# Top-k attention stream: two banks for transposes in turn, a split down projection, single-head products in the first batch

### What is the reference?

```python
def _topk_cross_attn(h, ctx, w_q, b_q, w_kv, b_kv, w_co, b_co):
    q = (h @ w_q + b_q).reshape(B, L, H, D)            # H = 16 heads, D = 16
    kv = (ctx @ w_kv + b_kv).reshape(B, Lc, 2, H, D)
    k, v = (kv[:, :, 0], kv[:, :, 1])
    scores = jnp.einsum('bqhd,bkhd->bhqk', q, k) / jnp.sqrt(jnp.float32(D))
    top_s, top_i = jax.lax.top_k(scores, TOPK)         # TOPK = 16
    attn = jax.nn.softmax(top_s, axis=-1)
    ...
    o = jnp.einsum('bhqk,bhqkd->bqhd', attn, vg).reshape(B, L, C)
    return o @ w_co + b_co

def _swiglu(h, w_m1, b_m1, w_m2, b_m2):
    u = h @ w_m1 + b_m1                                # HID = 1024
    a, b = (u[..., :HID], u[..., HID:])
    return jax.nn.silu(a) * b @ w_m2 + b_m2

h = _ln(x) * (1 + sc_mca) + sh_mca
h = _topk_cross_attn(h, context, w_q, b_q, w_kv, b_kv, w_co, b_co)
x = x + h * g_mca
h = _ln(x) * (1 + sc_mlp) + sh_mlp
h = _swiglu(h, w_m1, b_m1, w_m2, b_m2)
x = x + h * g_mlp
```

### What was edited?

Transposes of tiles and of token groups now share two banks, T[0] and A[1], taken in turn in the order in which PE comes to them; a bank is waited for by who used it two turns earlier. ACT copies a tile's transposes one step later than PE makes them (BACK = 4, LAG = 3). In the first 64 tiles the product with the values is made for one head at a time, every step, and not for four heads every fourth step. The down projection's first halves (hidden blocks 0 to 3) of tokens 0 and 1 wait for 4 hidden blocks alone, and the second halves are put later. GpSimd's `(e + 1) * g` becomes `e * g + g`. Several fillers move by one or two places.

```diff
+SINGLE = TILES
+BACK = 4
+DOWN_AT = {53: (0, 0), 54: (1, 0), 55: (0, 1), 56: (1, 1), 58: (2, 0), 59: (2, 1), 60: (3, 0), 61: (3, 1)}
+ADD_AT = {56: 0, 57: 1, 60: 2, 62: 3}
...
+        turns = []
+        for i in range(B * TILES + 32):
+            if 0 <= i - LAG < B * TILES:
+                turns.append(("tile", i - LAG))
+            if i >= 24 and (i - 24) % 16 == 0 and (i - 24) // 16 < B * G:
+                turns.append(("group", (i - 24) // 16))
+        turn_of = {u: n for n, u in enumerate(turns)}
+        TB = [T[0], A[1]]
+
+        def turn_bank(kind, i):
+            return TB[turn_of[kind, i] % 2]
...
         def up_at(n):
-            return 27 + (2 * n + 1) * 3 // 4
+            return 28 + (2 * n + 1) * 3 // 4
...
                     e = curve[:, j % 2, :]
                     pool.wait_ge(up_raw.handle, up_raw.at(L, f, j + 1))
                     pool.sem_inc(passed, 1)
-                    step.did(pool.tensor_scalar(e, e, 1.0, None, ALU.add))
-                    step.wait()
                     step.did(pool.tensor_tensor(e, e, gate_in[:, j % 2, :], ALU.mult))
                     step.wait()
+                    step.did(pool.tensor_tensor(e, e, gate_in[:, j % 2, :], ALU.add))
+                    step.wait()
                     pool.tensor_tensor(hid[:, j, :], ups[j % 2], e, ALU.mult).then_inc(hid_ready.handle, 1)
...
-                    act.activation(hT[:, j % 8, :], T[0][:, :], ACT.Copy).then_inc(pT_act.handle, 1)
+                    act.activation(hT[:, j % 8, :], turn_bank("tile", j)[:, :], ACT.Copy).then_inc(pT_act.handle, 1)
...
-                    if 0 <= i - LAG < B * TILES:
-                        turned(i - LAG)
+                    if 0 <= i - BACK < B * TILES:
+                        turned(i - BACK)
...
+                def bank_free(kind, i):
+                    n = turn_of[kind, i]
+                    if n >= 2:
+                        what, last = turns[n - 2]
+                        r = pT_act if what == "tile" else tok_ready
+                        pe.wait_ge(r.handle, r.before(L, last + 1))
+
                 def transposes(j):
                     pe.wait_ge(pn_ready.handle, pn_ready.before(L, j + 1))
-                    if j:
-                        pe.wait_ge(pT_act.handle, pT_act.before(L, j))
+                    bank_free("tile", j)
+                    bank = turn_bank("tile", j)
...
+                def product(p, g, t, r, k):
+                    m = NT * g + t
+                    return mm(O[rows(r), t * P:(t + 1) * P], vzs[p % 2][:, k, head(G * (g % 4) + r), :], hT[:, (G * m + r) % 8, k * P:(k + 1) * P],
+                              start=k == 0, stop=k == NT - 1)
...
+                def one_product(j):
+                    p, g, t, r = j // TILES, j // 16, j % 16 // G, j % G
+                    pe.wait_ge(pT_act.handle, pT_act.before(L, j + 1))
...
+                    for k in range(NT):
+                        x = product(p, g, t, r, k)
+                    if r == G - 1:
+                        x.then_inc(pv_done.handle, 1)
...
                 def down(f, t, part):
-                    if part == 0:
-                        if t == 0:
-                            pe.wait_ge(hid_ready.handle, hid_ready.at(L, f, NH))
-                        if t >= 2:
-                            pe.wait_ge(ffn_read.handle, ffn_read.at(L, f, t - 1))
+                    if t == 0 and part == 0:
+                        pe.wait_ge(sil_ready.handle, sil_ready.at(L, f, NH))
+                        pe.wait_ge(up_raw.handle, up_raw.at(L, f, NH))
+                        pe.wait_ge(hid_ready.handle, hid_ready.at(L, f, 4))
+                    if t == 0 and part:
+                        pe.wait_ge(hid_ready.handle, hid_ready.at(L, f, NH))
+                    if t >= 2 and part == 0:
+                        pe.wait_ge(ffn_read.handle, ffn_read.at(L, f, t - 1))
...
-                        if 52 <= c < 60:
-                            down(p - 1, (c - 52) // 2, c % 2)
+                        if c in DOWN_AT:
+                            down(p - 1, *DOWN_AT[c])
...
-                    if i >= 8 and i % G == 0 and (i - 8) // G < B * 16:
-                        products((i - 8) // G)
-                    if i >= 22 and (i - 22) % 16 == 0 and (i - 22) // 16 < B * G:
-                        tokens((i - 22) // 16)
+                    if 0 <= i - 6 < SINGLE:
+                        one_product(i - 6)
+                    if i >= 9 and i % G == 1 and SINGLE // G <= (i - 9) // G < B * 16:
+                        products((i - 9) // G)
+                    if i >= 24 and (i - 24) % 16 == 0 and (i - 24) // 16 < B * G:
+                        tokens((i - 24) // 16)
```

More of the change, by code:

```diff
@@ L612, in gated @@
                     pool.sem_inc(passed, 1)
-                    step.did(pool.tensor_scalar(e, e, 1.0, None, ALU.add))
-                    step.wait()
                     step.did(pool.tensor_tensor(e, e, gate_in[:, j % 2, :], ALU.mult))
                     step.wait()
+                    step.did(pool.tensor_tensor(e, e, gate_in[:, j % 2, :], ALU.add))
+                    step.wait()
                     pool.tensor_tensor(hid[:, j, :], ups[j % 2], e, ALU.mult).then_inc(hid_ready.handle, 1)
-                for i in range(-TILES - 4, (B + 1) * TILES):
+                for i in range(-TILES - 6, (B + 1) * TILES):
                     p, c = i // TILES, i % TILES
-                    if c == 22 and p >= 1:
+                    if c == 23 and p >= 1:
                         rstd_at(L, ffn_ln(p - 1))
-                    if c == 60 and 0 <= p + 2 < B:
+                    if c == 59 and 0 <= p + 2 < B:
                         rstd_at(L, query_ln(p + 2))
@@ L633, in top_layer @@
                             gated(p - 1, j)
-                    if c == 62 and p >= 1:
+                    if c == 63 and p >= 1:
                         b = p - 1
@@ L971, in filler @@
                             attended(p - 1)
-                        if c == 26:
+                        if c == 27:
                             ln_out(ffn_ln(p - 1), p - 1, 2)
@@ L995, in top_layer @@
                         second_exponentials(i)
-                    if i >= 20 and (i - 20) % 16 == 0 and (i - 20) // 16 < B * G:
-                        sums_out((i - 20) // 16)
+                    if i >= 22 and (i - 22) % 16 == 0 and (i - 22) // 16 < B * G:
+                        sums_out((i - 22) // 16)
             def router_layer(b):
@@ L1508, in scores @@
                     mm(S[i % NS][:, :], q[rows(r), g, t * P:(t + 1) * P], k[rows(r), g // 2, :], start=True, stop=True).then_inc(scores_ready.handle, 1)
+                def bank_free(kind, i):
[4 more added lines that the diff above has]
+                        pe.wait_ge(r.handle, r.before(L, last + 1))
                 def transposes(j):
                     pe.wait_ge(pn_ready.handle, pn_ready.before(L, j + 1))
-                    if j:
-                        pe.wait_ge(pT_act.handle, pT_act.before(L, j))
+                    bank_free("tile", j)
+                    bank = turn_bank("tile", j)
                     for k in range(NT):
-                        x = pe.transpose(T[0][:, k * P:(k + 1) * P], pn[:, j % 3, k * P:(k + 1) * P], ident[:, :])
+                        x = pe.transpose(bank[:, k * P:(k + 1) * P], pn[:, j % 3, k * P:(k + 1) * P], ident[:, :])
                     x.then_inc(pT_psum.handle, 1)
+                def product(p, g, t, r, k):
+                    m = NT * g + t
+                    return mm(O[rows(r), t * P:(t + 1) * P], vzs[p % 2][:, k, head(G * (g % 4) + r), :], hT[:, (G * m + r) % 8, k * P:(k + 1) * P],
+                              start=k == 0, stop=k == NT - 1)
                 def products(m):
@@ L1526, in products @@
                         for r in range(G):
-                            x = mm(O[rows(r), t * P:(t + 1) * P], vzs[p % 2][:, k, head(G * (g % 4) + r), :], hT[:, (G * m + r) % 8, k * P:(k + 1) * P],
-                                   start=k == 0, stop=k == NT - 1)
+                            x = product(p, g, t, r, k)
                     x.then_inc(pv_done.handle, 1)
+                def one_product(j):
+                    p, g, t, r = j // TILES, j // 16, j % 16 // G, j % G
+                    pe.wait_ge(pT_act.handle, pT_act.before(L, j + 1))
+                    if j % 16 == 0 and g:
+                        pe.wait_ge(ou_ready.handle, ou_ready.before(L, g))
+                    if j % TILES == 0:
+                        pe.wait_ge(v_ready.handle, v_ready.before(L, 2 * p + 2))
+                    for k in range(NT):
+                        x = product(p, g, t, r, k)
+                    if r == G - 1:
+                        x.then_inc(pv_done.handle, 1)
                 def tokens(g):
                     pe.wait_ge(ou_ready.handle, ou_ready.before(L, g + 1))
-                    if g:
-                        pe.wait_ge(tok_ready.handle, tok_ready.before(L, g))
```

(31 more changed lines are left out.)

### Where does the old version spend its time?

One profiled execution on the slowest core, in us unless ns is written; L12 is line 12 of the kernel. 1 busy time (PEld: TensorE's weight loads), 2 busy tenths in 40 slices (PEclk: granted clock), 3 DMA queues, 4 the chain that ended last, 5 costly groups with the idle time before them and its releaser, 6 DMA issues.

```text
span 3846.4 us, 44953 instructions
## 1 busy us (share of the span) xinstructions
PE 3421.2 (89%) x16432; PEld 1750.3 (46%) x16432; DVE 2031.8 (53%) x4482; ACT 1584.8 (41%) x2671; POOL 616.9 (16%) x550
## 2 busy tenths in 40 slices
PE   7899898998899998999988998788789999999996
PEld 4333444333555555444344334466564444444444
DVE  3555454562121222466544664144447899898982
ACT  1444444443211121344544444122225567566562
POOL 1000000000000000000000000000003346455464
PEclk8999999998899998899999999787777589888798
DMA  2000000000100001000000000200000000000000
GB/s 91 6 6 1 1 1 6 1 1 30 76 1 5 5 8 72 0 6 6 1 1 1 6 1 1 101 1 0 0 0 12 1 6 1 6 1 6 1 1 11
DMA packets 11417, 46.55 MB, mean 12 GB/s; under 512 B 1376, under 2 KB 5728, under 8 KB 9568
## 3 DMA queue, kind: packets, MB, share of 16 engines
q1 hardware_dynamic: 10656, 42.00, 3.0%
q0 software_dynamic: 576, 2.10, 0.2%
HBM read 42.00 MB, written 2.10 MB: 11 GB/s over the span
## 4 chain that ended last, share of the span: by engine, by line
PE 70%; DVE 11%; ACT 8%; POOL 5%; issue 5%; DMA 1%; another core or an unknown queue 0%; DVEq 0%; SPq 0%; POOLq 0%; ACTq 0%
PE S L1179 13%; PE O L1193 6%; PE A L1697 5%; PE S L1508 4%; ACT pT L739 3%; PE A L1156 3%; PE T L1707 3%; PE S L1431 2%; PE S L1156 2%; PE T L1515 2%; PE T L1290 2%; PE T L1234 2%; DVE tmp L2086 2%; PE T L1280 2%; DVE tmp L2104 2%
## 5 line engine op out<-in xcount | busy, mean ns | idle before, releaser
L739 ACT ACTIVATE pT<-S 128x512 f32<-128x512 f32 x1024 | 558.1, 596 | 921.7 <-PE S L1179 920.6
L1898 DVE TENSOR_REDUCE negmax<-S 128x1 f32<-128x512 f32 x512 | 353.3, 690 | 720.1 <-PE A L1156 569.4
L598 POOL TENSOR_TENSOR pn<-probs 128x512 f32<-128x512 f32 x256 | 325.0, 1273 | 411.1 <-ACT probs L917 404.8
L1179 PE MATMUL S<-W 32*128 32x512 f32 x1024 | 347.2, 659 | 48.9 <-ACT pT L739 47.4
L1179 PE MATMUL S<-stk 32*128 32x512 f32 x1024 | 345.6, 645 | 46.5 <-ACT pT L739 44.8
L1898 DVE TENSOR_REDUCE negmax<-A 128x1 f32<-128x512 f32 x512 | 348.2, 680 | 0.0
L1156 PE MATMUL S<-stk 32*128 32x512 f32 x512 | 306.0, 679 | 12.7 <-DVE negmax L1898 5.5
L1156 PE MATMUL A<-stk 32*128 32x512 f32 x512 | 306.0, 679 | 0.0
L1156 PE MATMUL S<-W 32*128 32x512 f32 x512 | 293.0, 652 | 5.3 <-issue 4.1
L1156 PE MATMUL A<-W 32*128 32x512 f32 x512 | 293.8, 654 | 0.0
L1515 PEld LDWEIGHTS T<-ident,pn 128*128 128x128 f32 x1024 | 128.5, 162 | 247.9 <-issue 170.5
(11 more groups left out here) (355 smaller groups left out, 5985.1 us busy)
## 6 DMA issues: line engine op xcount, KB each, us to landing
W<-in_w SPq DMA_DIRECT2D x4, 2048.0 KB, 12.9
cx<-in_ctxT SPq DMA_DIRECT2D x12, 512.0 KB, 3.7
W<-in_w SPq DMA_DIRECT2D x1, 4358.0 KB, 14.4
W<-in_w SPq DMA_DIRECT2D x1, 3328.0 KB, 16.5
stk<-in_pw SPq DMA_DIRECT2D x2, 1536.0 KB, 6.6
W<-in_w SPq DMA_DIRECT2D x1, 3072.0 KB, 15.0
stk<-in_pw SPq DMA_DIRECT2D x1, 2304.0 KB, 9.0
x_all<-in_x SPq DMA_DIRECT2D x4, 512.0 KB, 14.7
```

The costliest lines, as they stand in the source:

```text
L598: pool.tensor_tensor(pn[:, i % 3, :], probs[:, i % 2, :], probs2[:, i % 2, :], ALU.subtract).then_inc(pn_ready.handle, 1)
L739: act.activation(hT[:, i % 8, :], S[i % 2][:, :], ACT.Exp, scale=QSC).then_inc(exp_ready.handle, 1)
L1179: mm(S[i % 2][:, :], k[rows(r), g, t * P:(t + 1) * P], q[rows(r), g, :], start=True, stop=True).then_inc(second_psum.handle, 1)
L1898: dve.tensor_reduce(negmax[:, gg % 2, t, row:row + 1], F[i % 2][:, :], AX.X, ALU.max, negate=True).then_inc(max_ready.handle, 1)
```

### How fast was the old version?

| what | before |
|---|---|
| median of 3 runs (lowest to highest) | 3857.26 us (3850.78 to 3860.19) |
| the profiled execution's own time | 3848.22 us |
| its span | 3846.4 us |
| PE busy in the span | 3421.2 us (89%) |
| DVE / ACT / POOL busy | 2031.8 / 1584.8 / 616.9 us |
| first and last `MAX8 top<-S` of the stream | 2907.0 and 3756.7 us |
| one tile on DVE where it never waits, first maximum to first maximum | 3233.75 to 3236.39 us |
| POOL L598 waiting for ACT L917 in the stream | 404.8 us |
| ACT L924 (copy of the transposes) waiting for PE L1515 | 179.2 us |

### What was expected?

VectorE was taken to bound the last layer's attention stream at about 2.64 us a tile undisturbed, against 3.3 on average. Gains of 12 + 7 + 12 + 4 = 35 us off 3857 gave 3822 us, between 3795 and 3850.

### What happened to the run time?

The edit cost 0.58% of the run time.

| what | before | after |
|---|---|---|
| median (lowest to highest), 7 runs each | 3854.94 us (3850.70 to 3860.19) | 3878.17 us (3865.82 to 3892.05) |
| the profiled execution's span | 3846.4 us | 3873.2 us |
| first and last `MAX8 top<-S` of the stream | 2907.0, 3756.7 us | 2906.2, 3784.3 us |
| PE busy | 3421.2 us | 3439.7 us |

The ratio is 1.0058, 95% interval 1.0039 to 1.0076: the kernel became slower by about 23 us, where 35 us off were forecast. Up to the stream's first maximum the two profiled executions are within 1 us of each other, and from the last maximum to the end they take 89.7 and 88.9 us. The loss of the profiled execution arises between the two: 849.7 us before, 878.1 us after.

A forecast was written before the change was run, and what follows sets the result against it.

The forecast's parts named there:

- The bank and copy step: Attention stream: second bank and later copies take waits out of ScalarE's queue, perhaps 2 us a batch, 4 us in all.
- The single-head step: First batch: added single-head matmuls should hold the full clock, giving back about 12 us of some 200.
- The estimate of 0.85 us: Product with the values: one head alone estimated at 0.85 us, growing a tile from about 2.0 to 2.5 us.
- the lump of 12 us: First batch: about 12 us given back by single-head products, after allowing for the fillers and a slow start.
- The GpSimd step: Gated stretches: a 1.27 us operation replaces one of 1.49, saving 0.22 us on 32 blocks, 7 us.
- The down-projection step: Down projection: starting on the first four hidden blocks, the rest later, returns about 4 us a batch, 12 us.
- The way to the slower side: First batch: clock stays low, single-head products cost 1.2 us more on 64 tiles, about 3911 us; chance of slower 0.10.

### Why was the prediction wrong?

The change was forecast to take 35 us off and added about 23 us (ratio 1.0058, 1.0039 to 1.0076). The main cause is that ACT copies a tile's transposes out of their bank one step later, while tiles and token groups take two banks in turn. With nothing but that copy put back to the step of the transposes, the kernel took 3855.80 us and not 3878.17 us. With the late copy kept, but caught up in the two steps of each sixteen in which a group takes a bank, it took 3847.48 us. The second cause, smaller, is the product with the values made for one head at a time in the first batch: with four heads at a time there, and nothing else put back, the kernel took 3864.96 us. With both put back it took 3846.24 us, 8 us less than before, so the rest of the change, taken together, is no cause of the loss.

(Places are tile numbers within a batch of 64; step 3 and step 4 say how many steps after a tile's exponentials ACT copies its transposes; PE makes them at step 3.)

**The bank and copy step, forecast as 4 us of gain, failed outright.** The prediction saw that ACT would no longer wait for PE in its queue, and this wait did fall from 179.2 to 36.7 us. But ACT's wait for VectorE ahead of its next exponential rose from 68.8 to 153.9 us, so more than half of it only moved. And the prediction did not ask when a bank comes free once a token group stands between two tiles. A group turn in the order of two banks makes the distance from a tile to the next user of its bank one step shorter. With the copy at step 4, that user and the copy fall into the same step, and the copy stands behind an exponential that waits for GpSimd. In batch 4 PE stood still 3.15 us at place 40, the granted clock fell to its lower level for part of what followed (0.85 over the 34.0 us, against 1.00 in the 24.6 us of before), and the eight tiles there lost 8.6, 9.4 and 9.4 us in three batches. In place of 4 us gained, the late copy cost 22 us. With the copy at step 3 the same eight tiles took 25.5 us. Two banks in turn brought nothing by themselves: with the banks of before and the copy at step 3 the kernel took 3857.73 us.

**The single-head step, forecast as 12 us of gain, was right on the clock and wrong on the time.** The clock of the first batch rose from 0.64 to 0.90, as forecast. The batch shrank by 2.6 us only, and the first eight tiles of the next, where the first tiles still have products of single heads, took 31.9 us and not 23.2. Without single heads, the late copy kept, the kernel took 3864.96 us; so they cost about 13 us. Three things were missed.

1. The prediction put a tile of PE at 2.5 us. At full clock its operations, from start to start, take 1.05 + 0.59 + 0.99 = 2.63 us, just VectorE's 2.64: eight tiles without fillers do take 21.1 to 21.2 us. There is no room beside them. Where the first batch also has fillers, PE and not VectorE sets the pace. The changed kernel's timeline at places 8 to 15, full clock, shows a tile of 3.69 us (2945.59 to 2949.28) against VectorE's 2.64:

```profile
2945.59 1.12 PE L1525 MATMUL S<-stk 32*128 32x512 f32 x2
2946.64 0.65 PE L1540 MATMUL T<-ident,pn 128*128 128x128 f32 x4
2947.23 1.06 PE L1545 MATMUL O<-pT,vz 128*32 128x128 f32 x8
2948.22 1.13 PE L1612 MATMUL T<-W,cx 128*128 128x256 f32 x4
```

   One head's product takes 1.06 us, about what four heads take together in four column groups (1.08 us in the kernel before). The estimate of 0.85 us was low by a fifth, and the allowance for fillers, part of the lump of 12 us, too small: these eight tiles took 29.5 us where they had taken 21.7.

2. The product bank's handover. With a product in every step, the first of each sixteen waits for ACT's copy of the bank, which stands at the end of the same step. In the changed kernel that was a wait of 1.94 us at place 40 and one of 1.78 us at place 56 of the first batch, and the clock was at its lower level for 13.7 and 6.9 us around them. There scores, transposes and a single head (2.0 + 1.05 + 1.9 us) exceed VectorE's 2.64 us by far. With the transposes' copy at step 3 and this bank's copy moved to the head of its step, the kernel took 3822.32 us, not 3855.80, and the first batch 187.9 us, not 207.2, at a clock of 0.95. This is the same fault as the main cause, in another bank. How far the slow start of the second batch hangs on it is open: a wait of PE of 1.9 us ahead of the second batch's first scores is in the changed kernel and in the one with the moved copy. It is followed by 23.9 us at the lower clock in the first and by 3.4 us in the second.

3. The gain compared with. The late copy alone shortens the first batch: with four-head products and the late copy it took 189.6 us at a clock of 0.70, against 206.3 us with the copy at step 3. So single heads had little left to win against it. Why the late copy helps at the start was not isolated.

That the lower clock persists at all while PE looks busy was seen in the trace before (109.53 of 110 us at 0.53), and that single heads would lift it there was right. With the copy of the product bank moved, the clock stayed at 1.00 for 164 us of the first batch. By the Trainium skill, "TensorE: Matmul & The Clock Gate", Part 4, a transpose does not count as PE work for the clock in the way a matmul does; the trace agrees in so far as transposes are 1.1 of the 3.5 us of a tile in that stretch and it stays low, but no run here changes the transposes alone. Part 3 of the same page of the Trainium skill says that small matmuls placed in different parts of the array run at the same time, at about the span of one; here that is 1.08 us for four heads and 1.06 us for one.

**The GpSimd step, 7 us from a cheaper first operation on each hidden block, was right in the size of one block.** The operation fell from 1492 to 1275 ns, 0.22 us, on 32 blocks. Only at the end, where nothing but the gated blocks is left, does it surely count: block to block it is 3.91 us (3823.89 to 3827.80) against 4.16 us (3791.06 to 3795.22) before, which makes 2 us on eight blocks. Whether the other 24 blocks gave anything in the stream is not shown, as no run put the old operation back.

**The down-projection step, 12 us from starting on the first four hidden blocks, came out in its places.** Its wait on hidden blocks fell from 12.4 to 2.1 us, and places 48 to 63 of the last three batches took 185.1 us together against 197.8: 12.7 us less, where 12 were forecast. No run put the down projection alone back, so these are the places' times and not shown to be its doing alone. The prediction left out what other operations moved with it: with the late copy and the single heads both undone, places 16 to 31 took 175.5 us (57.9, 58.0, 59.6) against 161.1 before. This goes with the remaining parts together saving only 8 us (3846.24 against 3854.22). Fillers, the products of four heads and the token groups all stand one or two places later there, and none of them was put back alone.

The way to the slower side that the prediction named, a clock that stays low in the first batch (3911 us), was not what happened. The sum failed because two handovers of banks were taken as free. That the kernel with single heads, the transposes' copy at step 3 and the product bank's copy moved took 3822.32 us, the very time forecast, is chance: it is another kernel, and its parts are not those of the sum.

### What carries over to other kernels?

When a bank is shared in turn by users of different rhythm, write down, for the tightest place and not for the usual one, at which step the last reader frees it and at which step the next writer wants it; if both are the same step, whatever the reader's queue has ahead of it becomes a stall of the writer. Moving a copy later in one queue, or splitting work so that it wants a bank every step and not every fourth, shortens exactly that distance. Two catch-up steps in sixteen were worth 31 us here, and one copy moved to the head of its step 33 us (3822.32 against 3855.80), each measured against the same kernel without it. Single heads were a loss of 10 to 13 us with that handover in the way. Once it was cleared, the kernel with them was 24 us faster than the one with four heads and the same copy of transposes (3822.32 against 3846.24); four heads with the product bank's copy moved were not tried.

### What did the runs show that was not expected?

A stall of 2 to 3 us costs more than itself: at place 40 of batch 4, 3.15 us of PE standing still became 9.4 us over eight tiles, since the engine went on at half clock and the scores came late. The reverse also surprised: a higher clock, bought by making side-by-side matmuls one after another, was no gain by itself. The first batch took 189.6 us with four-head products at a mean clock of 0.70, and 200.3 us with single heads at 0.90.

A stretch at the lower clock can last although the engine never stops: behind a wait of 1.88 us PE was busy for all of 23.9 us at 0.50.
